# The attention's r row and its q maximum: a round trip through DRAM in place of TensorE transposes

### Which function is being tuned?

```python
h = relu(layernorm(x))
q = einsum('c,bcn->bn', wq, h);  k = einsum('c,bcn->bn', wk, h)
scores = q[:, None, :] + k[:, :, None]
scores = where(scores > 0, scores, 0.01 * scores)
att = softmax(scores, axis=-1)
agg = einsum('bcn,bmn->bcm', h, att)
x = x + relu(einsum('oc,bcm->bom', adj, agg) + bm[None, :, None])

h = relu(layernorm(x))
z_l = h @ W_lang.T;  z_g = h @ W_grav.T;  v = h @ W_V.T
A_l = relu(cosines of the rows of z_l) * not_eye
A_g = exp(-d2(rows of z_g) / (2 * sigma**2)) * not_eye
K = w * row_stochastic(A_l * adj) + (1 - w) * row_stochastic(A_g * adj)
x = x + (K @ v) @ W_O.T
```

### Which lines change?

The two numbers q and k of each position, and the per-partition maximum of q, lie side by side in one tile. SyncE stores the k columns and the maximum, 5 values of each of 128 partitions, to a scratch of 5 x 128 in DRAM, waits for the store, and loads the 640 values back into every partition. VectorE takes the maximum of the last 128 of them. GpSimd subtracts it from the q columns and clamps the row of 512, and ScalarE takes the row's exponential in place. The five transposes are gone. VectorE's maximum now comes after the row coefficients and ahead of the combination of K.

```diff
+            def spread_k(c):
+                sp.wait_ge(s.q_top_done, c.n + 1)
+                sp.dma_start(k_scratch.rearrange("s p -> p s"), qk[:, FT:2 * FT + 1],
+                             allow_slow_non_contiguous=True).then_inc(s.k_out, 16)
+                sp.wait_ge(s.k_out, 16 * (c.n + 1))
+                sp.dma_start(k_rows[:, :], k_scratch.rearrange("s p -> (s p)").partition_broadcast(P)).then_inc(s.k_in, 16)
...
             with sp.Fori(0, TURNS) as i:
                 for k in (1, 2):
                     b = Batch(2 * i + k, k % 2, i + k // 2)
+                    spread_k(after(b, 1))
                     store(after(b, -1))
                     load_next_x(after(b, 1))
...
-            def max_q(c):
-                pe.wait_ge(s.q_top_done, c.n + 1)
-                pe.wait_ge(s.gt_lo_done, FT * (c.n + 1))
-                row_of(bank[ROW_BANK][:, 0:P], q_top[:, 0:1]).then_inc(s.q_row_done, 1)
-
-            def rows_r(c):
-                pe.wait_ge(s.exps_done, 3 * (c.n + 1))
-                for j in range(FT):
-                    last = row_of(bank[ROW_BANK][:, j * P:(j + 1) * P], r_col[:, j:j + 1])
-                last.then_inc(s.r_row_done, 1)
...
                 values(b, 0)
-                max_q(c)
                 project(ul_hi, ul_lo, s.tl_done, TL_BANK, (0, 1))
                 project(ul_hi, ul_lo, s.tl_done, TL_BANK, (2, 3))
-                rows_r(c)
...
-            def copy_r(c):
-                act.wait_ge(s.r_row_done, c.n + 1)
-                nc.scalar.copy(r_row[:, :], bank[ROW_BANK][:, :]).then_inc(s.r_copied, 1)
+            def exp_row(c):
+                act.wait_ge(s.t_row_done, c.n + 1)
+                nc.scalar.activation(r_row[:, :], r_row[:, :], ACT.Exp, bias=neg_shift[:, 0:1],
+                                     scale=1 - SLOPE).then_inc(s.r_row_done, 1)
...
                 high_v(b, 0)
+                high_tl(b)
                 exps(c)
-                high_tl(b)
-                copy_r(c)
+                exp_row(c)
                 if finish:
                     high_kt(e)
                 high_pw(c)
...
+            def clamp_row(c):
+                pool.wait_ge(s.q_max_done, c.n + 1)
+                nc.gpsimd.tensor_tensor(q_col[:, :], qk[:, 0:FT], q_max[:, 0:1].broadcast_to((P, FT)),
+                                        ALU.subtract).then_inc(s.q_col_done, 1)
+                nc.gpsimd.tensor_scalar(r_row[:, :], k_rows[:, 0:N], q_max[:, 0:1], T_MAX, ALU.add,
+                                        ALU.min).then_inc(s.t_row_done, 1)
...
             def max_of_q(c):
-                dve.wait_ge(s.q_row_done, c.n + 1)
-                nc.vector.reduce_max(q_max[:, :], bank[ROW_BANK][:, 0:P], AX_X).then_inc(s.q_max_done, 1)
-
-            def columns(c):
-                dve.wait_ge(s.q_max_done, c.n + 1)
-                nc.vector.tensor_scalar(cols[:, 1, :], qk[:, :, 1], q_max[:, 0:1], T_MAX, ALU.add,
-                                        ALU.min).then_inc(s.cols_done, 1)
-                nc.vector.tensor_scalar(cols[:, 0, :], qk[:, :, 0], q_max[:, 0:1], None,
-                                        ALU.subtract).then_inc(s.cols_done, 1)
+                dve.wait_ge(s.k_in, 16 * (c.n + 1))
+                nc.vector.reduce_max(q_max[:, :], k_rows[:, N:N + P], AX_X).then_inc(s.q_max_done, 1)
...
                 top_q(c)
                 if finish:
                     masked_kernels(e)
-                max_of_q(c)
-                if finish:
                     row_scales(e)
-                columns(c)
                 low_v(b, 0)
                 if finish:
                     row_coefs(e)
+                max_of_q(c)
+                if finish:
                     combine(e)
                 low_tl(b)
                 weights_p(c, 0, FT // 2)
```

More of the change, by code:

```diff
@@ L105, in graph_layers_kernel @@
         gt_lo = sb("gt_lo", [P, FT, C + 2], f32r)
-        qk = sb("qk", [P, FT, 2])
-        q_top = sb("q_top", [P, 1])
+        qk = sb("qk", [P, 2 * FT + 1])
         q_max = sb("q_max", [P, 1])
-        cols = sb("cols", [P, 2, FT])
+        q_col = sb("q_col", [P, FT])
         a_col = sb("a_col", [P, FT])
         b_col = sb("b_col", [P, FT])
-        r_col = sb("r_col", [P, FT])
+        k_rows = sb("k_rows", [P, N + P])
         r_row = sb("r_row", [P, N])
@@ L157, in graph_layers_kernel @@
         OUT_BANK, LAST_OUT_BANK = S_BANK, [2, 3]
+        k_scratch = nc.dram_tensor("k_scratch", [FT + 1, P], f32)
         def two_tiles(t, i):
@@ L191, in graph_layers_kernel @@
             stats1 aggr1 var1 rstd1 shift1 h_done h_hi_done h_lo_done
-            gt_done gt_hi_done qk_done gt_lo_done q_top_done q_row_done q_max_done cols_done
-            exps_done r_row_done r_copied pw_done pw_hi_done pw_lo_done
+            gt_done gt_hi_done qk_done gt_lo_done q_top_done k_out k_in q_max_done q_col_done
+            exps_done t_row_done r_row_done pw_done pw_hi_done pw_lo_done
             yt_done rinv_done yt_scaled y_done relu_done x1_done
@@ L255, in _ @@
             for n in range(2):
+                spread_k(batch(n))
                 load_next_x(batch(n))
@@ L259, in _ @@
                     b = Batch(2 * i + k, k % 2, i + k // 2)
+                    spread_k(after(b, 1))
                     store(after(b, -1))
                     load_next_x(after(b, 1))
-            for n in range(2 * TURNS, B - 1):
-                store(batch(n))
+            for n in range(2 * TURNS + 1, B - 1):
+                spread_k(batch(n + 1))
+                store(batch(n - 1))
+            store(batch(B - 2))
             for r in range(RT):
@@ L444, in _ @@
             make_u(1, stage_b, 0)
-            max_q(FIRST)
             make_u(1, stage_b, 1)
-            rows_r(FIRST)
             make_u(1, stage_b, 2)
@@ L558, in exps @@
             def exps(c):
[L559 to L563, removed]
+                act.wait_ge(s.q_col_done, c.n + 1)
+                nc.scalar.activation(a_col[:, :], q_col[:, :], ACT.Exp).then_inc(s.exps_done, 1)
+                nc.scalar.activation(b_col[:, :], q_col[:, :], ACT.Exp, bias=neg_shift[:, 0:1],
                                      scale=SLOPE).then_inc(s.exps_done, 1)
-            def copy_r(c):
-                act.wait_ge(s.r_row_done, c.n + 1)
-                nc.scalar.copy(r_row[:, :], bank[ROW_BANK][:, :]).then_inc(s.r_copied, 1)
+            def exp_row(c):
+                act.wait_ge(s.t_row_done, c.n + 1)
+                nc.scalar.activation(r_row[:, :], r_row[:, :], ACT.Exp, bias=neg_shift[:, 0:1],
+                                     scale=1 - SLOPE).then_inc(s.r_row_done, 1)
             def high_pw(c):
@@ L628, in _ @@
             high_wv(1)
-            exps(FIRST)
             high_u(1, ug_hi, 0)
             high_u(1, ug_hi, 1)
-            copy_r(FIRST)
+            exps(FIRST)
+            exp_row(FIRST)
             high_pw(FIRST)
@@ L736, in _ @@
             power(rstd[:, 0, :], var_eps[:, 0, :], s.var1, 1, s.rstd1)
+            clamp_row(FIRST)
             power(rstd[:, 0, :], var_eps[:, 0, :], s.var1, 2, s.rstd1)
@@ L745, in turn @@
                 c, a = after(b, 1), after(b, 2)
+                clamp_row(c)
                 if norm0:
@@ L800, in low_gt @@
                     dve.wait_ge(s.gt_hi_done, FT * c.n + j + 1)
-                    nc.vector.tensor_copy(qk[:, j, :], bank[GT_BANK[j]][:, C:CQ]).then_inc(s.qk_done, 1)
+                    nc.vector.tensor_copy(qk[:, j:j + FT + 1:FT], bank[GT_BANK[j]][:, C:CQ]).then_inc(s.qk_done, 1)
                     nc.vector.tensor_tensor(gt_lo[:, j, 0:C], bank[GT_BANK[j]][:, 0:C], f(gt_hi[:, j, 0:C]),
@@ L806, in top_q @@
                 dve.wait_ge(s.qk_done, FT * (c.n + 1))
-                nc.vector.reduce_max(q_top[:, :], qk[:, :, 0], AX_X).then_inc(s.q_top_done, 1)
+                nc.vector.reduce_max(qk[:, 2 * FT:2 * FT + 1], qk[:, 0:FT], AX_X).then_inc(s.q_top_done, 1)
             def max_of_q(c):
-                dve.wait_ge(s.q_row_done, c.n + 1)
-                nc.vector.reduce_max(q_max[:, :], bank[ROW_BANK][:, 0:P], AX_X).then_inc(s.q_max_done, 1)
-            def columns(c):
-                dve.wait_ge(s.q_max_done, c.n + 1)
-                nc.vector.tensor_scalar(cols[:, 1, :], qk[:, :, 1], q_max[:, 0:1], T_MAX, ALU.add,
-                                        ALU.min).then_inc(s.cols_done, 1)
-                nc.vector.tensor_scalar(cols[:, 0, :], qk[:, :, 0], q_max[:, 0:1], None,
-                                        ALU.subtract).then_inc(s.cols_done, 1)
+                dve.wait_ge(s.k_in, 16 * (c.n + 1))
+                nc.vector.reduce_max(q_max[:, :], k_rows[:, N:N + P], AX_X).then_inc(s.q_max_done, 1)
             def weights_p(c, first, end):
-                dve.wait_ge(s.r_copied, c.n + 1)
-                dve.wait_ge(s.exps_done, 3 * (c.n + 1))
+                dve.wait_ge(s.r_row_done, c.n + 1)
+                dve.wait_ge(s.exps_done, 2 * (c.n + 1))
                 for j in range(first, end):
@@ L993, in _ @@
```

(3 more changed lines are left out.)

### Where does the old version spend its time?

How to read it: one execution, slowest core, us unless ns; L and a number is a source line. 1 busy time by engine, 2 the same in 40 slices (tenths; PEclk the granted TensorE clock), 3 DMA queues, 4 the chain that set the end, 5 groups by cost and what they waited for, 6 DMA issues and landing times.

```text
span 1126.0 us, 21132 instructions
## 1 busy us (share of the span) xinstructions
PE 1113.2 (99%) x7440; PEld 1009.8 (90%) x7440; DVE 897.1 (80%) x2732; ACT 610.3 (54%) x1182; POOL 79.5 (7%) x107
## 2 busy tenths in 40 slices
PE   8999999999999999999999999999999999999997
PEld 5899999989999989999989999989999989999986
DVE  4777888777888777888777888777888777889765
ACT  4655556555555555555555555555555555555641
POOL 0000000000000000000000000000000000000000
PEclk9999999999999999999999999999999999999999
DMA  5001000111000110000110100111100111100001
GB/s 205 20 20 38 24 25 28 37 37 37 28 24 23 37 37 37 33 23 19 37 37 37 37 19 19 37 37 37 37 19 19 37 37 37 37 19 20 20 20 38
DMA packets 20771, 38.54 MB, mean 34 GB/s; under 512 B 1808, under 2 KB 2320, under 8 KB 20752
## 3 DMA queue, kind: packets, MB, share of 16 engines
q1 hardware_dynamic: 20752, 38.28, 9.7%
HBM read 21.50 MB, written 16.78 MB: 34 GB/s over the span
## 4 chain that ended last, share of the span: by engine, by line
PE 97%; DVE 1%; ACT 1%; DMA 1%; issue 0%; SPq 0%; POOL 0%; DVEq 0%; POOLq 0%
PE bank L290 23%; PE bank L288 23%; PE bank L289 23%; PE bank L331 5%; PE bank L333 5%; PE bank L332 5%; PE bank L295 3%; PE bank L380 2%; PE bank L341 2%; PE bank L351 2%; PE bank L407 1%; DMA xt<-in_x 1%; PE bank L425 0%; SPq L240 0%; DVE pw L824 0%
## 5 line engine op out<-in xcount | busy, mean ns | idle before, releaser
L577 ACT ACTIVATE yt<-bank,rinv_col 128x256 f32<-128x256 f32 x128 | 56.9, 473 | 186.0 <-DVE rinv_col L833 186.0
L331 PE MATMUL bank<-gt_hi,pw_hi 128*128 128x258 f32 x512 | 145.3, 284 | 0.7 <-DVE pw_lo L762 0.5
L333 PE MATMUL bank<-gt_hi,pw_lo 128*128 128x258 f32 x512 | 144.8, 283 | 0.0
L332 PE MATMUL bank<-gt_lo,pw_hi 128*128 128x258 f32 x512 | 144.5, 282 | 0.0
L721 POOL TENSOR_TENSOR rstd<-var_eps,minus_half 128x2 f32<-128x2 f32 x64 | 55.3, 865 | 939.0 <-DVE var_eps L775 939.0
L288 PE MATMUL bank<-m_hi,h2t_hi 128*128 128x512 f32 x256 | 103.9, 406 | 0.0
L839 DVE TENSOR_TENSOR x<-xt,yn 128x512 f32<-128x512 f32 x64 | 41.4, 688 | 78.1 <-ACT yn L583 78.1
L288 PE MATMUL bank<-t_hi,h2t_hi 128*128 128x512 f32 x256 | 102.6, 401 | 0.0
L290 PE MATMUL bank<-m_hi,h2t_lo 128*128 128x512 f32 x256 | 101.6, 397 | 0.0
L289 PE MATMUL bank<-m_lo,h2t_hi 128*128 128x512 f32 x256 | 101.2, 395 | 0.0
L290 PE MATMUL bank<-t_hi,h2t_lo 128*128 128x512 f32 x256 | 100.8, 394 | 0.0
(11 more groups left out here) (158 smaller groups left out, 3130.3 us busy)
## 6 DMA issues: line engine op xcount, KB each, us to landing
xt<-in_x SPq DMA_DIRECT2D x32, 512.0 KB, 3.4
out_x<-result SPq DMA_DIRECT2D x31, 512.0 KB, 2.8
stage_a<-in_wl SPq DMA_DIRECT2D x4, 256.0 KB, 3.5
stage_b<-in_wg SPq DMA_DIRECT2D x1, 1024.0 KB, 8.2
x<-in_wv SPq DMA_DIRECT2D x1, 512.0 KB, 7.7
result<-in_wv SPq DMA_DIRECT2D x1, 512.0 KB, 8.4
out_x<-result SPq DMA_DIRECT2D x2, 256.0 KB, 2.0
wcat<-in_adj_wq_wk SPq DMA_DIRECT2D x1, 258.0 KB, 6.3
```

What stands on the lines that cost most here:

```text
L331: nc.tensor.matmul(dst, pw_hi[:, j, ms], gt_hi[:, j, :], start=(j == 0), stop=False)
L332: nc.tensor.matmul(dst, pw_hi[:, j, ms], gt_lo[:, j, :], start=False, stop=False)
L333: last = nc.tensor.matmul(dst, pw_lo[:, j, ms], gt_hi[:, j, :], start=False, stop=(j == FT - 1))
L577: nc.scalar.activation(yt[:, m, :], bank[YT_BANK[m]][:, 0:C], ACT.Copy, scale=rinv_col[:, m:m + 1]).then_inc(s.yt_scaled, 1)
```

### How fast was the old version?

| | |
|---|---|
| median of 3 runs | 1126.58 us (1126.42 to 1127.08) |
| the profiled execution's own span | 1126.0 us |
| TensorE busy | 1113.2 us, 99% |
| VectorE busy | 897.1 us, 80% |
| ScalarE busy | 610.3 us, 54% |
| GpSimd busy | 79.5 us, 7% |
| chain that ended last | TensorE 97%, VectorE 1%, ScalarE 1%, DMA 1% |
| granted TensorE clock, tenths | 9 in all 40 slices |
| DMA | queue 1: 20,752 packets, 38.28 MB, 9.7% of 16 engines' span |

### What happened to the run time?

Slower: a run takes 32.7% more time than it did.

The changed kernel takes 1494.45 us (median of 4 runs, 1492.61 to 1497.37) beside 1126.5 us: 1.327 times as long, 95% interval 1.325 to 1.329. It is 368 us slower. The profiled execution's span is 1493.2 us. (One turn of the kernel before takes 33.71 us, from 502.35 to 536.06 us.)

What follows compares the result with a forecast made beforehand. TensorE, busy 99% of the span, was taken to bound the kernel. Thirty turns 2.4 us later cost 72 us, the first batch some 3 us more: about 1,203 us, range 1,158 to 1,258 us.

Steps and rivals of the forecast that it cites:

- the size of the store: SyncE's store of 640 single elements to DRAM: 40 element packets on each of 16 engines, 3.3 us.
- 6.3 us for the trip: From VectorE's per-partition maximum at 521.9 us through store, wait and load, with gaps: row there at 528.2.
- The load: Broadcast load of 128 rows of 2.5 KB after the store: 2.8 us, about 2.0 us of it fixed.
- The mechanism: VectorE's in-order queue: the maximum delays the combination of K, so TensorE's transposes of K start at 530.0, not 527.62.
- 2.4: TensorE's transposes of K start 2.4 us later a turn, even with TensorE's own work shortened.
- 72 and 3 us: Loss from the later transposes of K: 72 us over thirty turns, some 3 us more in the first batch.
- its gain of 25 us: Five transposes a batch leave TensorE: at most 0.8 us a turn, some 25 us, if nothing new makes it wait.
- 1108: Strongest opposite case: both transfers land within 3.4 us together, K ready in time; chance of faster by over 0.2%: 0.06.
- GpSimd's clamp: Clamp on GpSimd, with exponential and weights, comes after the combination and should fit behind the remaining projections; no size given.

Runs made afterwards that it cites:

- the run with the strided clamp: Changed kernel with the scratch laid out partition by partition, store of 128 runs of 20 bytes, row read with a stride by GpSimd and VectorE: 1247.33 us, ratio 1.1053.

### Why was the prediction wrong?

**The main cause.** The prediction said slower, by some 77 us, to 1203 us. It was 368 us slower, to 1494 us. The time goes to one round trip a batch: a store of 640 single floats to neighbouring addresses in DRAM and the load that waits for it. It takes 13.2 us in the median of 32 batches, the store alone 8.3 us of it, and TensorE waits 299 us in all for what stands behind it; its granted clock, which falls in these waits, adds 61 us of slower work. With both transfers left out the kernel takes 1121.0 us; with the load alone, 1145.1 us; with the store's 640 elements 512 bytes apart in place of next to each other, 1224.1 us.

**The step that failed: the size of the store.** The prediction took a fixed part of 1.3 us and 50 ns for each of 40 element packets on an engine, 3.3 us, and with the load 6.3 us for the trip. Measured were 8.3 us for the store and 13.2 us for the trip. No row showed the 50 ns; the packets took 8 ns each and all moved within 1 us. What takes the time comes after: in two turns looked at the semaphore arrived 7 and 9 us after the last packet. It is the completion of the writes that is late, and a busy time per packet says nothing about it. It isn't the number of writes either: 256 in place of 640 to the same rows took as long (8.4 us to land, 1503.4 us in all). It is where they go: 640 writes 512 bytes apart landed in 2.1 us, and 128 runs of 20 bytes, packed, in 1.4 us (1247.3 us). The Trainium skill, page "DMA: Bandwidth & Descriptors", section "Anatomy of one DMA — SWDGE (gpsimd) path", says that a semaphore can't fire until the last byte is confirmed in the target memory, and that "This can cause a surprisingly long delay especially when the write target is HBM". It says so of DMAs issued from GpSimd, and these are SyncE's. The trace agrees, with 8.3 us to land and idle DMA engines. The fixed cost of about 2.0 us that this page of the Trainium skill states for that path is near the spaced store's 2.1 us, and far from the packed one's 8.3 us.

**The load was missed by less.** 2.8 us was said, 3.2 us it takes alone, 4.7 us behind the packed store. It shows 3.0 us in a turn where the store took 10.3 us, and 4.8 us in the next, where that took 8.4 us. In both the load's first packets moved 11 us after the store's issue (at 611.5 and 657.2 us, for stores at 600.33 and 646.37), though the load was issued at 610.63 and 654.74 us; without the store they moved 1.1 us after the load's issue. So part of the store's delay shows in the load when the semaphore comes early.

**The mechanism was right.** The prediction had VectorE's maximum block the combination of K behind it, and TensorE wait at K's transposes; that wait is 299 of the 328 us that it waits in all, where it waited 9 us before. With 13.2 us put for its 6.3, its own sum gives 9.3 us a turn in place of 2.4, or 279 us in 30 turns. But the place in the queue is not what costs. With K taken ahead of the row on both engines the kernel still took 1469.3 us, as the weights need the same row soon after, and TensorE then waited 278 us for them. The prediction's sums are slightly off besides: 72 and 3 us on top of 1126.6 are 1201.6 us, not 1203, and its gain of 25 us would give 1101.6 us, not 1108.

**Left out: the clock.** The prediction had TensorE pick up at full speed. In the turn looked at it is idle from 605.7 us, at 608.0 the granted clock falls to 1.2 GHz, and the transposes of K and the projection behind the wait run at it: from the first transpose to the first product with K and V it is 5.40 us in place of 2.93. Over the whole kernel the same 7280 matmuls were busy for 1162.1 us, and for 1100.7 us in the run without transfers: 61 us more. TensorE's idle time grew by 318 us, its busy time by these 61 us less 12.5 us for the transposes that are gone (1113.2 less 1100.7). Together that is the 367 us between the two spans.

**The gain was overrated, without consequence.** Five transposes fewer were put at up to 25 us. The 0.68 us for the four of the r row ran to the third product behind them; the next one starts 0.36 us after them:

```profile
526.10 0.60 PE L295 MATMUL bank<-ident,r_col 128*128 128x128 f32 x4
526.46 0.36 PE L288 MATMUL bank<-h2t_hi,ug_hi 128*128 128x256 f32 x1
526.66 0.28 PE L289 MATMUL bank<-h2t_lo,ug_hi 128*128 128x256 f32 x1
526.78 0.29 PE L290 MATMUL bank<-h2t_hi,ug_lo 128*128 128x256 f32 x1
```

With both transfers left out the kernel gained 6.3 us (1127.28 less 1121.01), 0.3 us a turn (33.4 us between two stores of results, where a turn before took 33.7), with 4.3 us lost in the first batch.

**GpSimd's clamp fitted in, as said, but not for free.** It takes 2.4 us, and TensorE waits for the weights only twice, in the first batch and the first turn. But VectorE combines K beside it, and the two instructions of the combination take 1.23 us in place of 0.88: 0.35 us a turn in the path that TensorE waits for.

### What carries over to other kernels?

A store of single elements to neighbouring DRAM addresses may be finished long after its packets are through: price it by its landing time, store whole runs from each partition or keep the pieces apart, and don't scale a packet's busy time. Before a transpose on TensorE is replaced by a trip through DRAM, compare the whole trip with the work between producer and first consumer; here VectorE had 3.4 us of work between the maximum and the first instruction that the row holds up in the old order, and 2.8 us in the new one, so even the fastest kernel tried that made the whole trip, 5.4 us, lost 8.5%. Where a new wait lets TensorE's granted clock fall, as here, add the slower work behind the wait to the wait itself.

### What did the runs show of the hardware that was not expected?

- The packed 4-byte writes: 8.3 us to land for 640 and 8.4 us for 256, against 2.1 us for 640 that lie 512 bytes apart. These times go with how many of the writes fall into one stretch of 512 bytes (128, or one), and not with their total. 128 runs of 20 bytes side by side, some 26 to each 512 bytes, landed in 1.4 us. That the writes queue up in the memory is argued, not shown, and so is which unit does it; distances other than 4, 20 and 512 bytes weren't tried, and with 128 writes in one stretch each comes from another partition, which no run separates from their number.
- TensorE's granted clock: 1.00 until 608.0 us and 0.50 after, where the engine had its last work at 605.7 us; and still 0.50 from 617 to 620 us, with TensorE busy all the time. In a turn of the run with the packed runs of 20 bytes TensorE waited 3.49 us, and the clock was at 0.50 behind it too (0.41 us for a product of the projection); in a turn with the spaced elements it waited 1.77 us, and the products took 0.28 us at a clock of 1.00. The mean over that whole run is 0.969, so other turns did not all keep it.
- The combination of K takes 0.88 us for its two instructions before, 1.23 us while the clamp runs on GpSimd (2.4 us), and 1.71 us beside a strided clamp of 2.9 us. The run with K taken ahead of the row has the same clamp, but no longer at the same time: there the combination takes 0.87 us again (479 ns for one instruction in the mean, in place of 643), and the clamp 2.00 us in place of 2.41. So it is the overlap that costs both engines time. The Trainium skill, page "SBUF — State Buffer", section "Who interferes with whom", says that a VectorE instruction with two SBUF inputs contends with a GpSimd instruction that reads SBUF. These rows fit it: kl and dist are both in SBUF.

The clamp's and the combination's rows in the run with the strided clamp, GpSimd's timeline and then VectorE's:

```profile
624.07 2.89 POOL L721 TENSOR_SCALAR r_row<-k_rows,q_max 128x512 f32<-128x512 f32 x1
```

```profile
624.22 1.71 DVE L916 SCALAR_TENSOR_TENSOR stage_b<-kl,row_coef,dist 128x256 f32<-128x256 f32 x2
```
